# Local and causal attention rewritten, with the four lanes of the second part beginning in the same round

**Profiler page.** How to read it: one execution, slowest core, us unless ns; L and a number is a source line. 1 busy time by engine, 2 the same in 40 slices (tenths; PEclk the granted TensorE clock), 3 DMA queues, 4 the chain that set the end, 5 groups by cost and what they waited for, 6 DMA issues and landing times.

```text
span 3647.5 us, 59243 instructions
## 1 busy us (share of the span) xinstructions
PE 3051.6 (84%) x21059; PEld 2378.2 (65%) x21059; DVE 2407.9 (66%) x8016; ACT 1940.9 (53%) x5581; POOL 1464.4 (40%) x1512
## 2 busy tenths in 40 slices
PE   4779999999999999847789768789677888687897
PEld 2358888888888888725466546567455666364675
DVE  4346666666666666566766776666777666867766
ACT  4644544544454455445556456656465655566563
POOL 3433433343343334363632174532356321636321
PEclk9679999999999999969999879899789999798998
DMA  1000000000000000020000000000000000000000
GB/s 27 1 1 1 2 1 1 2 1 1 1 1 1 1 1 1 4 63 1 1 1 1 7 6 1 1 1 1 12 1 1 1 1 4 9 1 1 1 1 6
DMA packets 19064, 15.87 MB, mean 4 GB/s; under 512 B 3024, under 2 KB 17488, under 8 KB 18768
## 3 DMA queue, kind: packets, MB, share of 16 engines
q1 hardware_dynamic: 18768, 12.08, 1.1%
HBM read 9.98 MB, written 2.10 MB: 3 GB/s over the span
## 4 chain that ended last, share of the span: by engine, by line
PE 27%; DVE 13%; ACT 7%; POOL 7%; issue 2%; DMA 1%; SPq 0%; DVEq 0%; POOLq 0%; ACTq 0%
PE psum L1167 3%; PE psum L849 3%; PE psum L1160 2%; PE psum L1154 2%; DVE work L792 2%; POOL small L1002 2%; ACT work L901 2%; POOL work L1015 2%; PE psum L1047 2%; ACT work L1194 2%; PE psum L843 2%; PE psum L835 2%; PE psum L1168 2%; ACT eight L888 1%; PE psum L836 1%
## 5 line engine op out<-in xcount | busy, mean ns | idle before, releaser
L636 POOL TENSOR_TENSOR a_turn<-a_turn,a_raw 128x544 f32<-128x544 f32 (+1 forms) x384 | 442.0, 1162 | 806.9 <-DVE a_raw L569 806.9
L420 PE MATMUL psum<-a_state 128*128 128x136 f32 x3072 | 415.0, 287 | 0.5 <-DVE a_state L575 0.5
L425 PE MATMUL psum<-a_raw 128*128 128x136 f32 x3072 | 406.7, 283 | 5.7 <-DVE a_raw L569 5.7
L420 PEld LDWEIGHTS psum<-a_state 128*128 128x128 f32 x3072 | 382.4, 194 | 30.2 <-issue 29.1
L425 PEld LDWEIGHTS psum<-a_raw 128*128 128x128 f32 x3072 | 375.0, 191 | 39.1 <-issue 28.2
L508 ACT ACTIVATE a_turn<-a_state 128x544 f32<-128x544 f32 (+1 forms) x320 | 181.5, 578 | 357.1 <-DVE a_state L575 355.4
L901 ACT ACTIVATE work<-work,small 128x128 f32<-128x128 f32 (+1 forms) x512 | 260.2, 509 | 201.6 <-DVE small L961 201.0
L569 DVE SCALAR_TENSOR_TENSOR a_raw<-a_state,psum 128x544 f32<-128x544 f32 x384 | 275.2, 719 | 114.5 <-PE psum L420 110.4
L1015 POOL TENSOR_SCALAR work<-work,small 128x128 f32<-128x128 f32 (+1 forms) x256 | 186.9, 739 | 308.4 <-DVE small L966 308.4
L575 DVE SCALAR_TENSOR_TENSOR a_state<-psum,a_turn 128x544 f32<-128x544 f32 x320 | 230.0, 722 | 116.1 <-PE psum L425 69.7
L1194 ACT ACTIVATE work<-work,small 128x128 f32<-128x128 f32 (+1 forms) x512 | 225.9, 442 | 123.8 <-DVE small L1227 123.4
(11 more groups left out here) (253 smaller groups left out, 7676.3 us busy)
## 6 DMA issues: line engine op xcount, KB each, us to landing
stream<-in_x SPq DMA_DIRECT2D x4, 512.0 KB, 6.1
x<-in_x SPq DMA_DIRECT2D x16, 128.0 KB, 2.1
out<-x SPq DMA_DIRECT2D x16, 128.0 KB, 1.8
b_wqkv<-in_b_wqkv SPq DMA_DIRECT2D x2, 768.0 KB, 4.9
f_w<-in_f_w SPq DMA_DIRECT2D x2, 341.0 KB, 5.7
b_rope<-in_b_rope SPq DMA_DIRECT2D x2, 256.0 KB, 3.9
b_wo<-in_b_wo SPq DMA_DIRECT2D x2, 256.0 KB, 5.7
d_w<-in_d_w SPq DMA_DIRECT2D x2, 256.0 KB, 2.8
```

Of the source, the lines that this page charges most:

```text
L420: mm = pe.matmul(out_of(j), st[:, j, 0:P], st[:, j, :], start=True, stop=True)
L425: mm = pe.matmul(out_of(j), diff[:, j, 0:P], diff[:, j, :], start=True, stop=True)
L636: pool.tensor_tensor(lin[:, :, columns], part[:, :, columns], diff[:, :, columns], ALU.subtract).then_inc(*did("pool.lin"))
```

**Old kernel.**

| what | value |
|---|---|
| median of 3 runs (lowest to highest) | 3637.32 us (3636.58 to 3651.31) |
| the profiled execution, its own time | 3649.06 us |
| its span in the profile | 3647.5 us |
| PE (TensorE matmul) busy | 3051.6 us (84%) |
| DVE (VectorE) busy | 2407.9 us (66%) |
| ACT (ScalarE) busy | 1940.9 us (53%) |
| POOL (GpSimd) busy | 1464.4 us (40%) |
| mean granted TensorE clock | 0.920 of full speed |

**Computes.**

```python
# block 2, for each of two layers; h = x with half of its features moved on by one token
q, k, v = split(h @ wqkv, 3)                       # 8 heads of 64
q, k = l2norm(q) * qs, l2norm(k) * ksc
q = q * cos * scale + rotate_half(q) * sin * scale
k = k * cos / scale + rotate_half(k) * sin / scale
x = x + local_attention(8 * q, k, v) @ wo          # softmax over a window of 64 and the 64 keys before it
x = x + gated_gelu_layer(layernorm(shift(x)))
# block 3: causal attention, 16 heads of 8
score = q @ k.T / sqrt(128) + m * (key - query)    # masked above the diagonal
out = softmax(score) @ v
# block 4: two of eight experts for each token, weighted by a softmax over the two logits
```

**Patch.** The lanes of the second part begin in the same round: the last argument of `interleave` goes from 3 to 0.

In the local attention the cosine products, the sum of the two products and the scaling of k by its norm move from DVE to POOL; the norms move from POOL's power to a logarithm and an exponential on ACT, with their table loaded ahead. Scores contract over the 64 rows of a head, in place of 128 rows half of which are zeros. Softmax weights are not divided before their transposes: the values carry a column of ones, the weighted sums come out with the tokens as rows and their divisor beside them, are divided there, and are transposed for the output projection. A pair of heads takes three rounds in place of four.

In the causal attention the masked copy of k is made once for a sequence in place of once for each four heads, scores contract over 32 rows in place of 128, and the weighted sums of four heads go to four groups of 32 output rows, again with a column of ones.

```diff
+        act.preload_act_table_set(LOG_AND_EXP)
...
             for c in range(HEADS_B // 2):
+
+                if c:
+                    pe.wait_ge(*at("dve.o"))
+                for i, (lo, hi) in enumerate(SPANS_B):
+                    for h in range(2):
+                        rows = slice(64 * h, 64 * h + 64)
+                        mm = pe.matmul(psum[:, 2 * lane + h, lo:hi], q_turn[lane][rows, c, i * P:(i + 1) * P],
+                                       k_turn[lane][rows, c, i * (P - WIN):i * (P - WIN) + hi - lo], start=True, stop=True)
+                        if i:
+                            mm.then_inc(*did(f"pe.scored{h}"))
+                yield
                 for h in range(2):
-                    bank = psum[:, 2 * lane + h, :]
-                    if c:
-                        pe.wait_ge(*at(("act.o0", "dve.o1")[h]))
-                    pe.matmul(bank[:, 0:P], four[lane][:, c, 0:P], eight[lane][:, h, c, 0:P], start=True, stop=True)
-                    pe.matmul(bank[:, P + P - WIN:KEYS], four[lane][:, c, P:SEQ],
-                              eight[lane][:, h, c, P - WIN:SEQ], start=True, stop=True).then_inc(*did(f"pe.scored{h}"))
-                yield
-                yield
-                for h in range(2):
-                    pe.wait_ge(*at(("pool.weighed0", "dve.weighed1")[h]))
+                    pe.wait_ge(*at(f"act.exped{h}"))
                     for n in range(3):
                         mm = pe.transpose(psum[:, 2 * lane + h, n * P:(n + 1) * P], ex[:, h, n * P:(n + 1) * P], ident[:, :])
                     mm.then_inc(*did(f"pe.turned{h}"))
                 yield
+
+                pe.wait_ge(*at("act.et0"))
+                pe.wait_ge(*at("dve.et1"))
                 for h in range(2):
-                    bank, v_of = psum[:, 2 * lane + h, :], c * P + 64 * h
-                    pe.wait_ge(*at(("act.et0", "dve.et1")[h]))
-                    pe.matmul(bank[0:64, 0:SEQ], v_sb[:, 0, v_of:v_of + 64], et[:, h, 0:SEQ], start=True, stop=False)
-                    pe.matmul(bank[0:64, P:SEQ], v_sb[:, 1, v_of:v_of + 64], et[:, h, SEQ:KEYS], start=False,
-                              stop=True).then_inc(*did(f"pe.o{h}"))
-                yield
-            pe.wait_ge(*at("act.o0"))
-            pe.wait_ge(*at("dve.o1"))
+                    for i in range(TPS):
+                        out = b0[:, 65 * (2 * h + i):65 * (2 * h + i) + 65]
+                        mm = pe.matmul(out, et[:, h, i * P:(i + 1) * P], values[lane][:, 0, 2 * c + h, :], start=True, stop=(i == 0))
+                        if i:
+                            mm = pe.matmul(out, et[:, h, 2 * P:KEYS], values[lane][:, 1, 2 * c + h, :], start=False, stop=True)
+                mm.then_inc(*did("pe.o"))
+                yield
+            pe.wait_ge(*at("dve.o"))
             for i in range(TPS):
                 for c in range(4):
-                    mm = pe.matmul(psum[:, 2 * lane, i * P:(i + 1) * P], o_t[c][:, i * P:(i + 1) * P], wo[layer][:, c, :],
+                    mm = pe.transpose(psum[:, 2 * lane + i, c * P:(c + 1) * P], o_rows[:, i, c * P:(c + 1) * P], ident[:, :])
+                mm.then_inc(*did(f"pe.turned{i}"))
+            yield
+            pe.wait_ge(*at("act.o_turn"))
+            pe.wait_ge(*at("dve.o_turn"))
+            for i in range(TPS):
+                for c in range(4):
+                    mm = pe.matmul(b0[:, i * P:(i + 1) * P], o_turn[:, c, i * P:(i + 1) * P], wo[layer][:, c, :],
                                    start=(c == 0), stop=(c == 3))
             mm.then_inc(*did("pe.wo"))
...
+                    act.activation(t1[:, i, :], psum[:, 2 * lane + i, :], ACT.Square).then_inc(*did(f"act.squared{i}"))
+                yield
+
+                act.wait_ge(*at("dve.clipped"))
+                act.activation(sm[:, 128:144], sm[:, 16:32], ACT.Ln).then_inc(*did("act.log"))
+                act.wait_ge(*at("act.log"))
+                norms = (sm[:, 96:112], sm[:, 32:48])[kind]
+                act.activation(norms, sm[:, 128:144], ACT.Exp, scale=-0.5).then_inc(*did("act.norm"))
+                yield
...
+                    mark = dve.tensor_reduce(out=sm[:, 16 + HEADS_B * i:16 + HEADS_B * (i + 1)], axis=AX.X, op=ALU.add,
+                                             in_=t1[:, i, :].rearrange("p (h d) -> p h d", d=HD_B))
+                mark.then_inc(*did("dve.ss"))
+                dve.wait_ge(*at("dve.ss"))
+                dve.tensor_scalar(sm[:, 16:32], sm[:, 16:32], 1e-24, None, ALU.max).then_inc(*did("dve.clipped"))
+                yield
+                if kind == 0:
+                    dve.wait_ge(*at("act.norm"))
+                    dve.tensor_scalar(sm[:, 112:128], sm[:, 96:112], -8.0, None, ALU.mult)
+                    dve.tensor_scalar(sm[:, 48:64], sm[:, 96:112], 8.0, None, ALU.mult).then_inc(*did("dve.q_scaled"))
+                yield
+                dve.wait_ge(*at("pe.turned1"))
+                dve.tensor_copy((q_turn, k_turn)[kind][lane][:, :, P:SEQ], quarters(b1)).then_inc(*did("dve.turned"))
+                yield
...
+                minus = sm[:, 112:128].rearrange("p (i h) -> p h i", i=TPS)[:, 2 * c:2 * c + 2, :]
+                pair = lambda lo: sm[:, lo:lo + 4].rearrange("p (h i) -> p h i", h=2)
+                dve.wait_ge(*at("dve.peak1"))
+                dve.tensor_tensor(pair(4), pair(0), minus, ALU.mult).then_inc(*did("dve.negated"))
+                yield
+                dve.wait_ge(*at("pe.o"))
+                o = b0[:, 0:260].rearrange("p (h i e) -> p h i e", h=2, i=2)
+                dve.reciprocal(pair(8), o[:, :, :, HD_B]).then_inc(*did("dve.inv"))
+                dve.wait_ge(*at("dve.inv"))
+                dve.tensor_tensor(o_rows[:, :, c * P:(c + 1) * P].rearrange("p i (h d) -> p h i d", h=2), o[:, :, :, 0:HD_B],
+                                  bc(pair(8), HD_B), ALU.mult).then_inc(*did("dve.o"))
+                yield
...
                                        ALU.mult).then_inc(*did(f"pool.sined{i}"))
                 yield
                 for i in range(TPS):
-                    own = slice(HEADS_B * i, HEADS_B * (i + 1))
-                    pool.wait_ge(*at(f"dve.clipped{i}"))
-                    pool.tensor_tensor((sm[:, 96:112], sm[:, 32:48])[kind][:, own], sm[:, 16:32][:, own], minus_half[:, 0:HEADS_B],
-                                       ALU.pow).then_inc(*did(f"pool.norm{i}"))
-                yield
+                    cos = rope[layer][:, 2 * kind, i, :].unsqueeze(1).broadcast_to([P, HEADS_B, HD_B])
+                    pool.wait_ge(*at(f"pool.sined{i}"))
+                    pool.tensor_tensor(by_head(x_, i), by_head(x_, i), cos, ALU.mult).then_inc(*did(f"pool.cosed{i}"))
+                yield
+                for i in range(TPS):
+                    pool.wait_ge(*at(f"pool.cosed{i}"))
+                    mark = pool.tensor_tensor(x_[:, i, :], x_[:, i, :], t2[:, i, :], ALU.add)
+                    if kind == 0:
+                        mark.then_inc(*did(f"pool.roped{i}"))
+                    else:
+                        mark.then_inc(*did("pool.sum"))
+                        pool.wait_ge(*at("act.norm"))
+                        pool.wait_ge(*at("pool.sum"))
+                        pool.tensor_tensor(by_head(x_, i), by_head(x_, i), bc(sm[:, 32 + HEADS_B * i:32 + HEADS_B * (i + 1)], HD_B),
+                                           ALU.mult).then_inc(*did(f"pool.roped{i}"))
                 yield
             for i in range(TPS):
                 pool.wait_ge(*at(f"pe.turned{i}"))
             pool.memset(ex[:, :, P:2 * P - WIN], 0.0).then_inc(*did("pool.gap"))
             yield
-            for c in range(HEADS_B // 2):
-                yield
-                pool.wait_ge(*at("dve.inv0"))
-                for i, (lo, hi) in enumerate(SPANS_B):
-                    mark = pool.tensor_scalar(ex[:, 0, lo:hi], ex[:, 0, lo:hi], sm[:, 4 + i:5 + i], None, ALU.mult)
-                mark.then_inc(*did("pool.weighed0"))
-                yield
-                yield
-                yield
-            yield
+            for _ in range(3 * (HEADS_B // 2) + 2):
...
                 mark = act.activation(gate[0:n, c, :], two[0:n, c // 2, (c % 2) * SEQ:(c % 2) * SEQ + SEQ], ACT.Gelu,
                                       bias=f_b1[layer][0:n, 1, c:c + 1])
             mark.then_inc(*did("act.gated"))
+            act.preload_act_table_set(LOG_AND_EXP)
...
             for g in range(QUADS):
-                pe.wait_ge(*at("pool.sep"))
                 for c in range(2):
-                    for h in range(2):
-                        bank = psum[:, 2 * lane + h, :]
-                        if c:
-                            pe.wait_ge(*at(("act.et0", "dve.et1")[h]))
-                        elif g:
-                            pe.wait_ge(*at("dve.written"))
-                        pe.matmul(bank[:, 0:P], q_t[:, 0:P], four[lane][:, 2 * c + h, 0:P], start=True, stop=True)
```

(127 more changed lines are left out.)

102 lines of the change are left out of this document (32 added, 70 removed).

**Estimate beforehand.** With all lanes in the same round, stages wait on one kind of engine at a time: 1,600 us for eight passes, 760 for four sequences and 1,540 before them give 3,900; predicted 3,880 us, range 3,540 to 4,130.

**Outcome.** The kernel now needs 4.8% more time.

The changed kernel took 3814.98 us (median of 4 runs, 3811.27 to 3818.57) against 3636.95 us for the kernel before beside it: ratio 1.048, 95% interval 1.045 to 1.051, so slower by 4.8%. The profiled execution has a span of 3817.2 us.

The account below looks back on a forecast made before the run.

Parts of the forecast that it names:

- the lanes' different steps: Second part, kernel before: lanes at different steps keep two and a half engines busy at once; PE 404 of 500 us.
- the products with sine and cosine: Local attention, POOL: 18.5 us per lane and layer, up from 13.5; 74 us per layer pass together, some 600 over eight.
- residuals, projections and exponentials: Second part, lanes in the same round: residuals wait for DVE, projections for PE, exponentials for ACT; no separate size.
- the removed work: Second part: the rewrite removes a fifth of all busy time, most of it from PE and DVE.
- the local weighted sums: Local attention on PE: narrower weighted sums save some of their time, the 164 us group among those named.
- 200 us for a pass: Four lanes, one pass: rope and projections 85 to 90 us, head pairs 60 to 70, output 13, forward 35; eight are 1,600.
- the products with the projections: Local attention, four lanes, one pass: rope and projections take 85 to 90 us.
- causal attention, experts and residuals of a sequence: Second part: about 190 us for each of four sequences, 760 us.
- Its strongest way to the other side: Second part: lanes drift apart, two engines stay busy, removed work counts in full; about 3,480 us; faster by over 0.5%: 0.22.

**Why the prediction was right, and where its sizes were off.**

The main cause is the common start of the four lanes. The rewrite alone (everything else in the change), with lanes three rounds apart, took 3,519 us against 3,640 for the kernel before and is a gain of 121 us; beginning the lanes in the same round costs 296 us on top of it, and 246 us when it is done alone to the kernel before (3,886 us). The change is slower because the cost of the common start is larger than the gain of the rewrite. Slower matmuls do not explain it: over the second part the granted clock was 0.81 with the lanes together and 0.84 with them apart, yet PE's busy time was 1,458 us together and 1,498 apart.

- The prediction said that the lanes' different steps are what keeps several engines busy, and that this would go. It went: over the second part the four engines' busy time fell from 5,183 to 4,420 us and the mean number of busy engines from 2.46 to 1.94, and with the lanes apart again the same work reached 2.29.
- It named the products with sine and cosine that q and k pass through, which the rewrite gathers on POOL, as the place, with an estimate of 74 us of POOL for the four lanes in a pass (one layer of local attention with its gated layer). The trace shows a stage of 75.1 us in which POOL is busy for 69.9, and the four lanes' products stand together in all eight passes. With all of them but the sine products back on DVE and the lanes still together the stage took 51.9 us and the kernel 3,634 us. The common start then costs 160 us in place of 296, so 136 us of its price come only where it meets the products on POOL. With the lanes apart these products cost 45 us (3,519 against 3,474): they hide behind other lanes' work for the most part, as it said, but not wholly.
- It said that residuals, projections and exponentials would queue up in the same way. The remaining 160 us fit that, and the residual stage shows it (DVE busy 19.3 of 29.3 us, PE 4.7), but no run took one of these stages by itself, so their shares stay open.
- Its estimate of the removed work, a fifth of all busy time and most of it from PE and DVE, was too large: 15% went, 440 of the 763 us from these two. One term that it counted on hardly came at all: the local weighted sums took 264 us (164.1 + 100.2) on PE before and 262 us after. The softmax weights became the stationary operand, and 1,024 matmuls of 256 and 128 columns became 1,536 of 65; one of 65 columns took 280 ns on average, as one of 128 columns had (278 ns). The scores and the causal weighted sums gave what was hoped for, 136 to 64 and 158 to 39 us in their largest groups.
- Its time was 65 us too long, 3,880 against 3,815. It took 200 us for a pass; the trace shows 191 (products 75.1, heads with output projection 79.1, gated layer 37.0), eight times 9 us. The term that was too large is the products with the projections, 85 to 90 us in its sum. For causal attention, experts and residuals of a sequence it took 190 us; the trace has 181 (residuals 29.3 and 22.6, causal attention 84.4, experts with their residual 44.5).
- Its strongest way to the other side was that the lanes drift apart until two engines are busy at once; it gave 3,480 us. That sum does not follow from its condition: four fifths of the kernel before's 5,314 us of busy time at two engines are 2,125 us, with 1,480 before them about 3,600. The lanes did not drift apart, and 1.94 engines, near the two it asked for, still meant 3,815 us. That the rewrite takes 3,519 us with its lanes apart, close to 3,480, does not bear that sum out.

What stays open: at the kernel before's 2.46 busy engines the rewrite with its lanes apart would take about 3,340 us and not 3,519. Of that gap the products on POOL are 45 us. The table loads of the second part went from 55 to 97, 1,283 ns each, which is 54 us of ACT; no run tells how much of that lies on the path. Nor did a run try another offset: a pair of heads takes four rounds in the kernel before, so that lanes three rounds apart stand at four different steps of it, but three rounds in the rewrite, where lanes three rounds apart stand at the same step of different pairs.

**What to carry to other kernels.**

When several lanes share the engines through queues in program order, lanes at the same step make the time follow the stages: it cannot be less than the sum, over the stages, of each stage's busiest engine. Here that sum is 472 us for the time in which each lane takes one sequence through the second part (the products, heads and gated layer counted twice), and the changed kernel took 563. Lanes at different steps are free of this bound, but that does not by itself bring the time near the busiest engine's total: with the lanes apart the rewrite took 493 us for the same (1,973 over four), of which PE was busy for 375. That is even a little more than 472. So waits within the stages count beside the bound, and how the loss divides between the two was not measured. A saving of work and the lanes' offset have to be judged apart, as a table of two by two runs. A long stage on one engine was cheap here where lanes are offset (45 us) and dear where they are not (181 us).

**What the runs showed of the hardware.**

- POOL and DVE hold each other up. A sine product of 128x256 on POOL took 724 ns in the changed kernel, and 905 ns on average in the run with lanes together where DVE did the cosine products and sums beside it; single ones rose from 0.72 to 1.25 us. The other way, a DVE scaling of 128x16 took 163 ns in that run, where POOL stood idle, and 1,083 ns on average in the changed kernel, where it falls among POOL's products: 0.76 us among those of 0.72 us and 1.30 us among those of 1.27 us. From that run and from the changed kernel, groups by shape:

```profile
L1006 POOL TENSOR_TENSOR work<-work,b_rope 128x256 f32<-128x256 f32 x128 | 115.9, 905 | 212.5 <-ACT work L887 212.5
...
L959 DVE TENSOR_SCALAR small<-small 128x16 f32<-128x16 f32 x32 | 5.2, 163 | 0.0
```

```profile
L942 DVE TENSOR_SCALAR small<-small 128x16 f32<-128x16 f32 x32 | 34.7, 1083 | 0.0
```

  The Trainium skill says, in "SBUF — State Buffer", section "Who interferes with whom", that a VectorE instruction with two inputs in SBUF contends with a GpSimd instruction that reads SBUF, that scalings in a two-port mode do so too, and that whoever comes later waits for the whole instruction. Both rows agree with it.

- Two narrow contractions run beside each other. Local scores over 64 rows, two heads in turn, took 117.9 us (64.1 + 53.8) in place of 253.2 us (135.7 + 117.5) over 128 rows, with as many matmuls of as many columns. In the changed kernel's trace the two heads' matmuls of 192 columns start 7 ns apart and take 325 ns each. The groups of 128 columns, before and after:

```profile
L835 PE MATMUL psum<-eight,four 128*128 128x128 f32 x512 | 117.5, 314 | 51.0 <-POOL work L1009 51.0
```

```profile
L840 PE MATMUL psum<-k_turn,q_turn 64*128 64x128 f32 x512 | 53.8, 287 | 0.0
```

  The Trainium skill's "TensorEngine Tiling (Array Packing)", section "Theoretical Speedup", gives up to two times for a dimension of 64. The trace agrees in the main: 2.1 times by these busy times, and 1.9 times against the kernel before with its lanes together too (226.5 us).

- The granted clock followed the stages: 0.64 of full speed on average in the products, where PE was busy for 31.6 of 75.1 us, and 0.99 in the heads behind them, where it was busy for 68.2 of 79.1. The 512 transposes of q and k fall where it is low: in the changed kernel one took 421 ns in the median, against 272 ns for the shortest, and between 2170 and 2190 us the clock stood at the lower of its two levels, 0.50, with PE idle for the first half and at the transposes of q in the second. All 512 took 138.1 us in the changed kernel and 105.0 us in the same kernel with its lanes apart.
